# Order of the first loads, layout of the node array, and place of the first products in a graph-network kernel

### Which function is being tuned?

```python
def gat(h, mask, W, ...):                 # L0 (twice), L2 and L3, slopes 0.2, 0.01, 0.2
    Wh = h @ W
    e = leaky_relu(Wh @ a_src + (Wh @ a_dst).T + c)
    att = softmax(where(adj > 0, e, NEG_INF), axis=1)
    return att @ Wh                       # elu in L0 and L3
def mean_layer(x, adj, weight, bias):     # L1
    a = (adj == 1).astype(x.dtype)
    x1 = a @ x / sum(a, axis=1)
    return concatenate([x1, x], axis=1) @ weight + bias
x = layernorm(x + L0(x, adj)); x = layernorm(x + L1(x, adj))
x = layernorm(x + L2(x, adj)); x = layernorm(x + L3(x, adj))
```

### What does the change do?

The turned nodes and the nodes are issued behind the four quarters of tile 0 and ahead of tile 1. The host lays the nodes out as 128 rows of 64 x 64 numbers, so that each partition reads one run of 16 KB where it read 64 runs of 256 B before. TensorE folds tile 0 and then does the first five groups of products; after that the products that belong to a turn stand ahead of the fold of the next tile, not behind it. VectorE cuts the diagonal of tile 0 before it waits for the nodes and takes the first five products. No arithmetic is added or removed.

```diff
--- before.py
+++ after.py
@@ -454,8 +454,6 @@
         @block.sync
         def _(sp):
             sp.dma_start(w[0:C + 1, :], blob_in).then_inc(w_loaded, 16)
-            sp.dma_start(x_turned[0:C, :], xt_in).then_inc(xt_loaded, 16)
-            sp.dma_start(x[:, :, :], x_in.rearrange("(t p) c -> p t c", p=P)).then_inc(x_loaded, 16)
 
             def tiles_of(dram, g):
                 return dram.rearrange("(t p) c -> t p c", p=P)[bass.ds(g * UT, UT), :, :].rearrange("t p c -> p t c")
@@ -477,6 +475,8 @@
                     sp.dma_start(adjq[:, r, :], adj_t[bass.ds(t, 1), :, r * QC:(r + 1) * QC].rearrange(
                         "a p j -> p (a j)")).then_inc(conv_loaded[r], 16)
             build_load(0, True)
+            sp.dma_start(x_turned[0:C, :], xt_in).then_inc(xt_loaded, 16)
+            sp.dma_start(x[:, :, :].rearrange("p t c -> p (t c)"), x_in).then_inc(x_loaded, 16)
             for t in range(1, 10):
                 build_load(t, False)
                 if t in (4, 6, 9):
@@ -632,8 +632,6 @@
             mm.then_inc(w_mm, 1)
             pe.wait_ge(w_cp, 2)
 
-            pe.wait_ge(xt_loaded, 16)
-
             def turn(n, g, b, path):
 
                 u = unit_no(n, g) + path.turns
@@ -806,15 +804,16 @@
             def build_and_first_layer():
 
                 def fold_tile(t):
+                    for f in first_of(t - 1):
+                        first_product(f)
                     if t < NT:
                         fold(t, t % 2)
-                    for f in first_of(t - 1):
-                        first_product(f)
-
+
+                pe.wait_ge(sparse_const, SPARSE_CONSTS)
+                fold(0, 0)
+                pe.wait_ge(xt_loaded, 16)
                 for f in range(BEFORE_FOLDS):
                     first_product(f)
-                pe.wait_ge(sparse_const, SPARSE_CONSTS)
-                fold(0, 0)
                 for g in range(TURNS):
                     lists, scored, added, turned = g - 1, g - 2, g - 3, g - 5
                     fold_tile(g * UT + 1)
@@ -1629,10 +1628,11 @@
 
             def build_and_first_layer():
 
+                build_count.start(0, 0, 1)
+                cut_diagonal(0, 0)
+                dve.wait_ge(x_loaded, 16)
                 for f in range(BEFORE_FOLDS):
                     take_products(0, f)
-                build_count.start(0, 0, 1)
-                cut_diagonal(0, 0)
                 for g in range(TURNS):
                     lists, scored, added, out_of, turned = g - 1, g - 2, g - 3, g - 4, g - 5
                     if has(g):
@@ -1721,7 +1721,6 @@
                     row_of_edges(0, 0, e)
                 pipelined(dve, turn_of, VEC_LAG[l])
 
-            dve.wait_ge(x_loaded, 16)
             dve.wait_ge(sparse_const, SPARSE_CONSTS)
 
             build_and_first_layer()
@@ -1781,7 +1780,7 @@
     from concourse.bass_utils import run_bass_kernel_spmd
 
     arrays = {
-        "x": np.ascontiguousarray(x),
+        "x": np.ascontiguousarray(np.asarray(x).reshape(NT, P, C).transpose(1, 0, 2).reshape(P, NT * C)),
         "x_turned": np.ascontiguousarray(np.asarray(x).T),
         "adj": np.ascontiguousarray(adj),
         "weights": packed(weights),
```

### What does the profiler show before the change?

One profiled execution on the slowest core, in us unless ns is written; L12 is line 12 of the kernel. 1 busy time (PEld: TensorE's weight loads), 2 busy tenths in 40 slices (PEclk: granted clock), 3 DMA queues, 4 the chain that ended last, 5 costly groups with the idle time before them and its releaser, 6 DMA issues.

```text
span 2383.4 us, 40383 instructions
## 1 busy us (share of the span) xinstructions
PE 1691.4 (71%) x12234; PEld 1395.4 (59%) x12234; DVE 1664.3 (70%) x7055; ACT 956.2 (40%) x1277; POOL 1378.9 (58%) x1420
## 2 busy tenths in 40 slices
PE   4666777777866538888884866664888884776665
PEld 3334454444545538777783756654787773675665
DVE  2568888888898635888773554444787874687776
ACT  4567777777773013333331211111333321333232
POOL 2023533424434476777727777777677775677773
PEclk9778787788786555666655555555555555555555
DMA  9999999999993121222202222222122221122111
GB/s 329 318 381 418 404 400 406 398 408 407 401 406 133 20 34 24 35 32 34 33 17 34 36 35 35 33 34 34 29 36 32 35 34 29 25 35 33 34 32 22
DMA packets 133795, 337.00 MB, mean 141 GB/s; under 512 B 76749, under 2 KB 78797, under 8 KB 100782
## 3 DMA queue, kind: packets, MB, share of 16 engines
q1 hardware_dynamic: 89774, 286.41, 31.9%
q0 software_dynamic: 43840, 48.49, 13.0%
HBM read 321.38 MB, written 13.40 MB: 140 GB/s over the span
## 4 chain that ended last, share of the span: by engine, by line
DMA 28%; PE 21%; POOL 17%; issue 16%; DVE 11%; ACT 5%; SPq 1%; DVEq 1%; ACTq 0%; POOLq 0%
DMA adjq<-adj 24%; PE ps L801 12%; POOL arena L574 12%; POOL adjq L574 5%; DMA arena<-table,arena 4%; PE ps L646 3%; ACT arena L1021 2%; PE ps L864 2%; PE ps L783 2%; DVE arena L1548 1%; ACT arena L1009 1%; PE ps L661 1%; ACT arena L1032 1%; SPq L477 1%; DVE arena L1601 1%
## 5 line engine op out<-in xcount | busy, mean ns | idle before, releaser
L574 POOL DMA_INDIRECT arena<-table,arena x1226 | 1221.8, 997 | 845.0 <-issue 406.9
L801 PE MATMUL ps<-arena 128*128 128x66 f32 x3652 | 732.1, 396 | 171.6 <-DVE arena L1601 91.5
L801 PEld LDWEIGHTS ps<-arena 128*128 128x128 f32 x3652 | 720.8, 308 | 182.2 <-issue 142.8
L1009 ACT ACTIVATE arena<-adjq 128x2048 bf16<-128x2048 int32 x256 | 489.0, 1910 | 207.5 <-DMA adjq<-adj 206.0
L1032 ACT ACTIVATE arena<-arena 128x1408 f32<-128x1408 bf16 (+3 forms) x128 | 187.5, 1466 | 594.0 <-DVE arena L1515 335.3
L1515 DVE TENSOR_SCALAR arena<-arena 128x128 bf16<-128x128 bf16 x1520 | 368.3, 277 | 0.6 <-issue 0.4
L744 PE MATMUL ps<-arena 128*128 128x512 bf16 (+2 forms) x1792 | 325.0, 353 | 0.0
L744 PEld LDWEIGHTS ps<-arena 128*128 128x128 bf16 x1792 | 146.7, 117 | 181.7 <-issue 128.3
L1021 ACT ACTIVATE arena<-ps 128x512 bf16<-128x512 f32 (+2 forms) x300 | 156.2, 572 | 196.2 <-PE ps L864 196.1
L574 POOL DMA_INDIRECT adjq<-table,arena x144 | 139.4, 968 | 125.1 <-DMA table<-tab 82.4
L783 PE MATMUL ps<-arena 128*128 128x48 bf16 x1504 | 69.9, 212 | 195.0 <-DVE arena L1548 195.0
(11 more groups left out here) (192 smaller groups left out, 2001.5 us busy)
## 6 DMA issues: line engine op xcount, KB each, us to landing
adjq<-adj SPq DMA_DIRECT2D x256, 1024.0 KB, 8.8
arena<-table,arena POOLq DMA_INDIRECT x1226
table<-tab SPq DMA_DIRECT2D x80, 138.0 KB, 3.3
adjq<-table,arena POOLq DMA_INDIRECT x144
arena<-x_turned SPq DMA_DIRECT2D x1, 2048.0 KB, 14.9
result<-nodes SPq DMA_DIRECT2D x16, 128.0 KB, 2.0
w<-weights SPq DMA_DIRECT2D x1, 346.8 KB
nodes<-x SPq DMA_DIRECT2D x1, 0.2 KB, 23.1
```

What stands on the lines that cost most here:

```text
L574: pool.indirect_dma_start(feat_of(l, g, b)[:, e, :], None, rows, bass.IndirectOffsetOnAxis(ap=idx[:, at:at + 1], axis=0)).then_inc(gathere ...
L801: mm = pe.matmul(ps[:, 6, k * TC:(k + 1) * TC], row(j), edges(e), start=first, stop=last)
L1009: act.activation(ab[:, b, r * QC:(r + 1) * QC], adjq[:, r, :], ACT.Copy, accum_out=rs[:, bass.ds(t, 1), r]).then_inc(converted, 1)
```

### How fast was the old version?

| | before |
|---|---|
| median of 3 runs | 2384.74 us (2381.99 to 2388.21) |
| the profiled execution | 2385.37 us, span 2383.4 us |
| PE busy | 1691.4 us (71%) |
| DVE busy | 1664.3 us (70%) |
| ACT busy | 956.2 us (40%) |
| POOL busy | 1378.9 us (58%) |
| DMA adjq<-adj in the chain that ended last | 24% of the span |
| mean granted TensorE clock | 0.622 of full speed |

### What was expected?

It took adjacency transfers on one saturated queue as the bound where the change acts. Its only term, 4.8 us off the nodes' load, gave 2384.7 - 4.8 = 2379.9 us; it predicted 2379.5 us, between 2372 and 2387 us.

### Faster or slower?

New time over old: 0.998, so close to no change.

Over 19 runs of each, the kernel after the change took 2377.79 us (2373.39 to 2384.85) and the kernel before 2381.76 us (2377.38 to 2388.21). The ratio is 0.998, 95% interval 0.9972 to 0.9988: about 4 us less (2381.76 - 2377.79), and by the interval 3 to 7 us.

What follows compares the result with a forecast made beforehand.

Steps and rivals of the forecast that it cites:

- The sum: Nodes' load: 2.1 MB cost about 9.7 us, 4.9 us in long runs; 2384.7 - 4.8 = 2379.9 us.
- Bound by the queue, and the rest shifts with it: Adjacency build: ends with the last byte of one saturated queue; ScalarE waits 178.8 us; later stages should shift with it.
- Reordering alone shortens nothing: Load queue: the same bytes stand ahead of the last tile; early ScalarE and VectorE work on tile 0 only makes slack.
- Products ahead of the folds counted as zero: VectorE: much of its 35.8 us of waiting for products goes, but the adjacency isn't held up by it: zero gain.
- The two ways out: Turned nodes at 427 GB/s: about 6 us more saved, 2374 us; or products delay folds by 8.1 us, 2393 us.
- Short runs: Load queue, slices 15 to 24: nodes arrive at about 217 GB/s, the adjacency behind them at about 427 GB/s.

### Why was the prediction right?

**The main cause.** The 2 MB of nodes stand ahead of nearly all of the adjacency on one saturated queue. Read as 8192 runs of 256 B they hold it for about 9.2 us (in the kernel before they landed 9.23 us behind the turned nodes), and as 128 runs of 16 KB for 4.6 us (4.56 us in the kernel after). The adjacency behind them comes that much earlier: with the layout alone by 3.94 us at its first quarter and 4.27 us at tile 2. With the layout alone the kernel took 2380.4 us beside 2385.73, a ratio of 0.9978 (0.997 to 0.9987); the whole change gave 0.998 (0.9972 to 0.9988). With the nodes loaded three times behind tile 0, long runs in place of short ones took 14.26 us off (about 10 to 18 by the intervals), 4.75 for each load. This last comparison is the strongest, since its effect is three times as large beside the same scatter of the runs.

**The sum.** It had one term, the difference of the nodes' transfer at about 217 and about 427 GB/s, 4.8 us, and gave a ratio of 0.998. That was measured: about 4 us less of 2381.76, 3 to 7 by the interval. On the queue the term measured 4.67 us in the whole change (9.23 - 4.56) and 4.19 with the layout alone (9.23 - 5.04). The forecast of 2379.5 us was made from a median of 2384.74 for the kernel before; over 19 runs that median is 2381.76. This moved the starting point by 3.0 us, more than the 1.7 us between the forecast and the measured 2377.79. The forecast also lay 0.4 us under its own sum of 2379.9, for which it gave no reason.

**Bound by the queue, and the rest shifts with it.** Held. ScalarE's waits alone don't show it, since the queue in turn waits for ScalarE to free the buffers. That the queue was never without work is seen in the kernel before from 40 to 760 us (length; busy time of PE, PEld, DVE, ACT and POOL; clock, DMA share, GB/s):

```profile
40.00:760.00 720.00, 523.12 (x4326) 323.58 (x4324) 591.52 (x1981) 518.65 (x564) 243.95 (x243) 0.80 0.99 382
```

The DMA engines were busy for 0.99 of that stretch, VectorE for 0.82 and ScalarE for 0.72. And two more loads of the nodes in short runs moved the start of the conversion by 19.0 us and the kernel's time by 16.9 us (13 to 20). The 2.1 us that the medians lack at the end lie within that interval, so no slack that takes up such time was found.

**"Reordering alone shortens nothing".** Held at the front, and at the end it is supported but not settled. With tile 0 first, ScalarE starts 20 us earlier, but the same bytes still stand ahead of the last tile: it then idles for 15.40 us, and with the order alone the first quarter of tile 2 starts at 48.05 us, where it was 48.28. At the end three comparisons stand. The order of loads and products without the layout took 0.9983 of the time before (0.9972 to 0.9993), which by itself reads as a gain of 4 us. The whole change took 0.998 and the layout alone 0.9978, so the order added nothing to the layout. And with the nodes loaded three times in short runs the kernel took 1.0071 in the new order and 1.0069 in the old one. If the two gains were real and added up, the whole change would have come out at about 0.9961 (0.9978 x 0.9983), outside its interval. An effect of 1 or 2 us stays possible, and so does a gain that the order gives only where the layout doesn't; no trace shows where it would be. From the last quarter of tile 63 to the end of the kernel the eight traces took 1641.9 to 1649.0 us, with no pattern by order.

**Products ahead of the folds counted as zero.** Held. The products moved ahead of the folds, with nothing else changed, took VectorE's waits for first products from 35.8 to 0.8 us and raised its waits for converted tiles from 35.2 to 75.5 us; the ratio was 0.9994 (0.9982 to 1.0007). A wait removed from an engine that itself waits for the queue turns up again at its next wait.

**The two ways out.** The first was that the turned nodes might have been slow because short runs mixed with them, worth 6 us more. They weren't: with the nodes in long runs and the old order they landed at 16.62 us (16.36 before), and behind tile 0 in the whole change they took 10.4 us after the last quarter of the tile (27.64 - 17.22), about 200 GB/s for 2.1 MB. The Trainium skill, page "SBUF — State Buffer", section "Door 1: The DMA port swizzle (why `[64,N]` ≈ `[32,N]`)", states that partitions 0 to 63 reach only 8 of the 16 ports, and gives 196 GB/s for them at 1 MiB. The trace's 200 GB/s into 64 partitions, beside 427 GB/s into 128, agrees.

The second was that a product ahead of a fold delays the fold, by one wait of 8.1 us. No such loss shows in the time: with the products moved ahead alone the ratio was 0.9994, at most 1.0007, which leaves under 2 us. In the traces a smaller delay isn't settled. With that move alone the quarters of tile 2 started within 0.5 us of the old time, and the first one of tile 7 3.5 us late. But with three loads of the nodes and the products in their old place, the distance from the kernel before also grew between these two tiles, by 2.7 us (from 19.16 to 21.87). A part of it arises around a batch of stores of the table on the same queue: there ScalarE started the first quarter of tile 7 11.0 to 13.7 us after the quarter ahead of it in the eight traces, least in the kernel before.

**Short runs.** The 217 GB/s of runs of 256 B was read from the trace. The Trainium skill, page "DMA: Bandwidth & Descriptors", section "Why small descriptors are slow (HBM only)", puts a run of 256 B at 11 cycles where 8 carry data, as the first of two overheads. By that alone the nodes would take an estimated 1.4 times the time of long runs. The traces have 2.0 times (9.23 and 4.56 us), so the measurement decides, and this overhead alone doesn't account for it. What the rest is, no run here shows.

**What the trace of the whole change shows beside it.** At tile 2 the kernel after was 2.89 us ahead of the kernel before and not 4.6. The first quarters of tile 0 were converted from 7.72 and 10.53 us, 2.81 apart; with the nodes put back into short runs, where the queue is the same up to that point, they were 2.42 apart. The turned nodes landed at 27.64 us, and at 25.66 to 25.77 us in the three other traces with tile 0 first. So about 1.9 us of that front are of this execution and not of the change.

### What carries over to other kernels?

Where one saturated queue bounds a long stage, a transfer at its front is worth what it holds the queue for, wherever the engines behind it seem to wait. Changing the order of transfers that must all be done can move a wait from one engine to another and leave the end where it is; here it added nothing to the layout. So read the rate slice by slice, and look for a stretch in which the queue is busy at half the bytes; giving it long runs on each partition is a change of the layout on the host that adds no work on the chip. To weigh an effect that is as small as the scatter of the runs, triple it: a saving of 4.7 us for one load stood out as 14 us for three. Here the same view shows larger things as well: around the three batches of stores of the table the queue falls to about 100 GB/s.

### What did the runs show of the hardware?

- A transfer of 2.1 MB into 128 partitions held the queue for 8.3 to 9.5 us in runs of 256 B and for 4.6 to 5.0 us in runs of 16 KB, by the landings in the eight traces; in slices of the traces that is about 217 GB/s and up to about 430 GB/s.
- The same bytes into 64 partitions took 10.0 to 10.8 us in runs of 32 KB in the four traces with tile 0 first, so half of the partitions cost at least as much as the short runs.
- The pace of the first MBs of a program isn't fixed. The first two quarters of tile 0 were 2.42 to 2.44 us apart in three executions and 2.81 in a fourth with the same queue up to there.
- Where the first stores of the table (138 KB each, nearly all packets under 512 B) stand among the loads, the DMA engines are busy and move little: 108 GB/s from 75 to 81 us of the kernel before, where the adjacency alone goes at about 427.
- From the first quarter of tile 2 to the last one of tile 63 it took 684.2 to 689.4 us in the eight traces of this kernel and its variants, so one trace alone doesn't resolve 4 us in this stage.
